# Graph layers that wait chunk by chunk for their edge batches, and expert weights split between the batches

**Trace summary.** How to read it: one execution, slowest core, us unless ns; L and a number is a source line. 1 busy time by engine, 2 the same in 40 slices (tenths; PEclk the granted TensorE clock), 3 DMA queues, 4 the chain that set the end, 5 groups by cost and what they waited for, 6 DMA issues and landing times. The chain is left out here.

```text
span 3848.8 us, 54533 instructions
## 1 busy us (share of the span) xinstructions
PE 3041.0 (79%) x18080; PEld 2742.6 (71%) x18081; DVE 2367.4 (62%) x5039; ACT 1547.4 (40%) x3141; POOL 1411.8 (37%) x921
## 2 busy tenths in 40 slices
PE   2454454200999994999959999999999999999888
PEld 2444453100888893888848988998998899899777
DVE  7999996520777886555565555455555545555457
ACT  2344442110444552333344444444444444444365
POOL 1577888888776774877810000000000000000000
PEclk9999998655999996999979999999999999999889
DMA  9877334684667665445264434343443433344110
GB/s 396 268 228 197 39 48 102 173 267 87 179 166 203 184 144 170 123 100 137 33 213 138 132 119 129 120 132 116 132 132 112 136 120 120 128 130 133 47 34 29
DMA packets 378074, 538.46 MB, mean 140 GB/s; under 512 B 125779, under 2 KB 283642, under 8 KB 374458
## 3 DMA queue, kind: packets, MB, share of 16 engines
q1 hardware_dynamic: 251076, 487.82, 37.2%
q0 software_dynamic: 119088, 19.33, 8.7%
q10 hardware_dynamic: 7750, 29.17, 2.0%
HBM read 398.99 MB, written 137.25 MB: 139 GB/s over the span
## 5 line engine op out<-in xcount | busy, mean ns | idle before, releaser
L506 POOL DMA_INDIRECT plane_w<-pair,slot x392 | 653.7, 1668 | 192.8 <-issue 128.5
L500 POOL DMA_INDIRECT plane_a<-pair,slot x392 | 625.5, 1596 | 265.4 <-issue 124.0
L607 PE MATMUL bank<-ring_hi,h_hi 128*128 128x448 f32 x1750 | 650.6, 372 | 51.0 <-DVE ring_lo L1718 45.6
L1718 DVE TENSOR_TENSOR ring_lo<-ring_lo,ring_hi 128x448 fp32r<-128x448 f32 x875 | 521.5, 621 | 223.7 <-ACT ring_hi L1119 223.4
L1119 ACT ACTIVATE ring_hi<-ring_lo 128x448 fp32r<-128x448 f32 x875 | 496.7, 576 | 379.3 <-PE bank L607 371.5
L607 PE MATMUL bank<-ring_lo,h_hi 128*128 128x448 f32 x1750 | 641.5, 367 | 0.0
L607 PE MATMUL bank<-ring_hi,h_lo 128*128 128x448 f32 x1750 | 641.3, 366 | 0.0
L554 POOL DMA_DIRECT2D v_lo<-gru_v x5 | 3.6, 724 | 1376.8 <-PE bank L607 1307.0
L607 PE MATMUL bank<-gring_hi,hs_hi 128*128 128x512 f32 (+2 forms) x700 | 261.3, 373 | 253.8 <-DVE gring_lo L1433 253.8
L607 PEld LDWEIGHTS bank<-ring_hi,h_hi 128*128 128x128 f32 x1750 | 330.2, 189 | 78.2 <-DVE h_lo L1785 43.6
L1736 DVE SCALAR_TENSOR_TENSOR gates_sb<-bank,bhh,gates_sb 128x448 f32<-128x448 f32 x70 | 47.9, 684 | 516.9 <-ACT gates_sb L1143 516.9
(11 more groups left out here) (353 smaller groups left out, 6753.3 us busy)
## 6 DMA issues: line engine op xcount, KB each, us to landing
ring_lo<-plane_w SPq DMA_DIRECT2D x175, 1120.0 KB, 5.4
gring_lo<-plane_a SPq DMA_DIRECT2D x50, 1280.0 KB
plane_a<-nat SPq DMA_DIRECT2D x25, 1600.0 KB, 43.7
plane_w<-nat SPq DMA_DIRECT2D x100, 400.0 KB
w_hl<-w_split SPq DMA_DIRECT2D x16, 2048.0 KB
part_in<-in_L_ffn_W SPq DMA_DIRECT2D x16, 1024.0 KB
w_split<-part_hi SPq DMA_DIRECT2D x16, 1024.0 KB
w_split<-part_lo SPq DMA_DIRECT2D x16, 1024.0 KB
```

Of the source, the lines that this page charges most:

```text
L500: g_.indirect_dma_start(out=plane, out_offset=bass.IndirectOffsetOnAxis(slot[:, t:t + 1], 0), in_=pair[:, k, t:t + 1], in_offset=None, com ...
L506: g_.indirect_dma_start(out=plane_w, out_offset=bass.IndirectOffsetOnAxis(slot[:, n:n + 1], 0), in_=pair[:, 0, n:n + 1], in_offset=None, c ...
L607: last = mm(ps, lhs[x], rhs[y], start=start and n == 0, stop=stop and n == 2)
L1718: V.tensor_tensor(ring_lo[:, t, :], ring_lo[:, t, :].bitcast(FP32), ring_hi[:, t % HS, :].bitcast(FP32), ALU.subtract).then_inc(lo_rdy, 1)
```

**Timings so far.**

- median of three runs (all: 3851.7, 3852.66, 3855.38): 3852.66 us
- span of the profiled execution: 3848.8 us
- TensorE busy: 3041.0 us (79%)
- VectorE busy: 2367.4 us (62%)
- ScalarE busy: 1547.4 us (40%)
- GpSimd busy: 1411.8 us (37%)

**Task.**

```python
_o = jnp.argsort(dst, stable=True)          # the inputs: edges come sorted by dst
src = src[_o]; dst = dst[_o]

ew  = clip(abs(edge_weight), 1e-6)          # graph block 1: two layers on |w|
deg = segment_sum(ew, col) + 1.0;  dis = rsqrt(deg)
for W, b, g, be in layers_1_and_2:
    xw  = h @ W
    agg = segment_sum((dis[row]*ew*dis[col])[:, None] * xw[row], col) + (dis*dis)[:, None]*xw
    h   = relu(layernorm(agg + b, g, be)) + h
# expert block 1: 8 experts (256 -> 1024 -> 256), top 2 per node
for i in range(5):                          # graph block 2: recurrent, on the signed w
    m   = h @ weight[i]
    agg = segment_sum(m[src] * edge_attr[:, None], dst)
    h   = gru_cell(agg, h, w_ih, w_hh, b_ih, b_hh)
# expert block 2: 2 experts chosen for all nodes
```

**Modification.**

- Edges are laid out batch by batch: batch b now holds the edges 1792*b to 1792*b + 1791 of the input's order, 14 in a row for each partition, where a partition held 392 in a row.
- From the smallest target of each batch a table `landed_by` is worked out on the chip: for every chunk of columns, how many stores must have landed. Layer 1 and the first recurrent layer wait for that number, chunk by chunk, and later layers for all.
- The expert weights are split in 32 parts of half the size, three per batch from batch 16 on, inside the compare loop.
- The normalisation of x moves to ScalarE, early in the batches, and the products of the recurrent weights go between the first batches. Layer 1's inputs are scaled tile by tile, the rounded part on ScalarE.
- 14 small operations that make `hit_hi` become two large ones.
- Of the stores to `plane_w`, 14 batches (18 before) come ahead of the experts, 6 (10) between their steps and 8 (0) after them.

```diff
-W1 = 18
-FB, FIRST_W = 13, 9
-BP, P0 = 18, 4
+W1, WM = 14, 20
+FB, B0, FIRST_W = 8, 3, 9
+I0, IP = 8, 6
-PW = WW // 2
-PARTS = 2 * X0
+PW = WW // 4
+PARTS = 4 * X0
...
@@ sync: edges, x, fill of the planes, weight parts
-            for tile, v in ((srci, "src"), (dsti, "dst"), (w, "edge_weight")):
-                rows = lambda lo, hi: a[v][lo * ET:hi * ET].rearrange("(p t) -> p t", t=ET)
-                sp.dma_start(tile[0:FULL, :], rows(0, FULL)).then_inc(edges_in, 16)
...
+            for tile, v in ((dsti, "dst"), (srci, "src"), (w, "edge_weight")):
+                by_batch = tile.rearrange("p (b g) -> p b g", g=G)
+                sp.dma_start(by_batch[:, 0:WHOLE, :], a[v][0:WHOLE * BE].rearrange("(b p g) -> p b g", p=EP, g=G)).then_inc(edges_in, 16)
...
             for n in range(FW * NT):
-                sp.wait_ge(scat_a, 16 * G * (n // FB + 1))
+                sp.wait_ge(placed, B0 + n // FB + 3)
...
-            sp.wait_ge(placed, NB + 2)
+            sp.wait_ge(v_ps, 4 * LAYERS)
             load_part(0)
             for n in range(PARTS):
...
-                sp.wait_ge(scat_a, 16 * G * (BP + n // 2))
                 sp.wait_ge(part_l, n + 1)
...
@@ sync: panels of layer 1 and of the first recurrent layer
-            sp.wait_ge(scat_a, 16 * ET)
+            sp.wait_ge(prepared, LIMITS)
             for q in range(2 * GCH):
                 c = q % GCH
+                if q < GCH:
+                    landed = sp.value_load(landed_by[0:1, c:c + 1], min_val=16 * G, max_val=16 * ET)
+                    sp.wait_ge(scat_a, landed)
+                    hold(sp)
+                if q == GCH:
+                    sp.wait_ge(scat_a, 16 * ET)
...
+            def wait_panels_w(c):
+                landed = sp.value_load(landed_by[0:1, GCH + c:GCH + c + 1], min_val=16 * G, max_val=16 * ET)
+                sp.wait_ge(scat_w, landed)
+                hold(sp)
...
-            sp.wait_ge(scat_w, 16 * ET)
+            wait_panels_w(0)
...
+            for c in range(1, GC):
+                wait_panels_w(c)
+                for r in range(RR):
+                    load_panel_w(0, c, r)
+            sp.wait_ge(scat_w, 16 * ET)
...
@@ gpsimd: stores to plane_w between and after the expert steps
-                for n in range(G * W1 + G * (NB - W1) * i // ST, G * W1 + G * (NB - W1) * (i + 1) // ST):
+                for n in range(G * W1 + G * (WM - W1) * i // ST, G * W1 + G * (WM - W1) * (i + 1) // ST):
                     scatter_w(n)
             scatter_result(ST - 2)
             scatter_result(ST - 1)
...
+            for n in range(G * WM, ET):
+                scatter_w(n)
...
@@ vector: compare, and the parts between the batches
-                for g in range(G):
-                    last = V.tensor_scalar(hit_hi[:, c, g, :], row[:, 0:NT], at(dhi, g), at(wabs, g), ALU.is_equal, ALU.mult)
-                last.then_inc(compared, 1)
+                over = lambda x: x[:, bass.ds(n * G, G)].rearrange("p (g a) -> p g a", a=1).to_broadcast([EP, G, NT])
+                link(V.tensor_tensor(hit_hi[:, c, :, :], row[:, 0:NT].rearrange("p (a k) -> p a k", a=1).to_broadcast([EP, G, NT]), over(dhi), ALU.is_equal))
+                V.tensor_tensor(hit_hi[:, c, :, :], hit_hi[:, c, :, :], over(wabs), ALU.mult).then_inc(compared, 1)
...
+            def compares_and_parts(i, turn, first):
+                for b in range(KB):
+                    n, more = 3 * b, 0 if first else IP
+                    compare(KB * i + b + 1, (b + 1) % KB, i + (b + 1) // KB, (n + more, turn + n // 2))
+                    rest_of_part(n + 1 + more, turn + (n + 1) // 2)
+                    place(KB * i + b, b % 2)
+                    rest_of_part(n + 2 + more, turn + (n + 2) // 2)
...
-            v.wait_ge(x_in, 32)
-            layernorm(res, res)
             v.wait_ge(deg_done, 1)
...
+            for t in range(NT):
+                v.wait_ge(x_scaled, NT + t + 1)
+                V.scalar_tensor_tensor(hs0_lo[:, t, :], res[:, t, :], dis[:, t:t + 1], hs0_hi[:, t, :].bitcast(FP32), ALU.mult, ALU.subtract).then_inc(hs_ready, 1)
```

More of the change, by code:

```diff
@@ L58 @@
 RR = NT // RB
+KEYS, LOWS, UNDERS, LIMITS, OFFSETS, DEGREES = range(1, 7)
 TOKEN_GROUPS = (0, 8, 16, 22, NT)
@@ L342, in load_part @@
             def load_part(n):
-                e, m = n // 2, n % 2
-                src = (a["L0_ffn_W1"][e, :, :], a["L0_ffn_W2"][e, :, :])[m]
-                k = (KD, H0 // 128)[m]
+                e, m = n // 4, n % 4
+                src = (a["L0_ffn_W1"][e, m % 2 * 128:m % 2 * 128 + 128, :], a["L0_ffn_W2"][e, m % 2 * 512:m % 2 * 512 + 512, :])[m // 2]
+                k = (1, 4)[m // 2]
                 sp.dma_start(part_in[:, n % 2, :].rearrange("p (k h) -> p k h", k=k), src.rearrange("(k p) h -> p k h", p=128)).then_inc(part_got[n % 2], 16)
-            sp.wait_ge(placed, NB + 2)
+            sp.wait_ge(v_ps, 4 * LAYERS)
             load_part(0)
             for n in range(PARTS):
[L351 to L354, removed]
                 if n + 1 < PARTS:
@@ L358, in _ @@
                     load_part(n + 1)
-                sp.wait_ge(scat_a, 16 * G * (BP + n // 2))
                 sp.wait_ge(part_l, n + 1)
                 for x, half in enumerate((part_hi, part_lo)):
-                    sp.dma_start(w_split[n // 2, x, n % 2 * (PW // PC):(n % 2 + 1) * (PW // PC), :, :].rearrange("c p n -> p c n"),
+                    sp.dma_start(w_split[n // 4, x, n % 4 * (PW // PC):(n % 4 + 1) * (PW // PC), :, :].rearrange("c p n -> p c n"),
                                  half[:, n % 2, :].bitcast(FP32).rearrange("p (c n) -> p c n", n=PC)).then_inc(part_kept[n % 2], 16)
-            for b in range(2):
-                sp.wait_ge(part_kept[b], 32 * X0)
+            sp.wait_ge(placed, NB + 2)
             for l in range(2):
@@ L437, in _ @@
             sp.wait_ge(nat_ready, NT)
+            for b in range(2):
+                sp.wait_ge(v_kept[b], 16 * ((LAYERS + 1 - b) // 2))
             sp.dma_start(whh, a["L1_gnn_w_hhT"].rearrange("(k p) g -> p k g", p=128)).then_inc(gru_in, 16)
+            sp.dma_start(v_lo[:, :, :].bitcast(FP32), gru_v[0:D, :].rearrange("(k p) g -> p k g", p=128)).then_inc(gru_in, 16)
             sp.dma_start(bih[:, :], a["L1_gnn_b_ihT"]).then_inc(gru_in, 16)
@@ L445, in load_chunks_w @@
                         load_panel_w(i, c, r)
-            with sp.Fori(0, LAYERS - 1) as i:
+            for c in range(1, GC):
[3 more added lines that the diff above has]
+            sp.wait_ge(scat_w, 16 * ET)
+            for r in range(RR):
+                load_panel_w(1, 0, r)
+            with sp.Fori(1, LAYERS - 1) as i:
                 load_chunks_w(i)
@@ L545, in _ @@
             scatter_result(ST - 1)
[L547 to L551, removed]
+            for n in range(G * WM, ET):
+                scatter_w(n)
+            with pool.Fori(1, LAYERS) as i:
                 pool.wait_ge(gates, 2 * GC * i + 1)
@@ L571, in _, with products_v @@
             last.then_inc(keyT_ps, 1)
+            def products_v(i):
+                n = 4 * i
+                for m in range(KD):
+                    for lo, hi in ((0, 512), (512, 768)):
+                        if n >= 4:
+                            pe.wait_ge(v_out, n - 3)
+                        for k in range(KD):
+                            last = mm(bank[4 + n % 4][:, 0:hi - lo], wt_sb[:, i, k, m * 128:(m + 1) * 128], wih[:, k, lo:hi], start=(k == 0), stop=(k == KD - 1))
+                        last.then_inc(v_ps, 1)
+                        n += 1
+            pe.wait_ge(vw_in, 16 * (1 + LAYERS))
+            products_v(0)
+            pe.wait_ge(prepared, UNDERS)
+            pe.wait_ge(keyT_sb, 1)
+            mm(bank[3][:, 0:2 * GCH * NB], ones[:, :], under.rearrange("p c b -> p (c b)"), start=True, stop=True).then_inc(keyT_ps, 1)
             def sum_batch(n, c):
@@ L584, in sum_batch @@
                 last.then_inc(summed, 1)
-            with pe.Fori(0, NB // 2) as i:
+            products_v(1)
+            for i in range(2):
+                for b in range(2):
+                    sum_batch(2 * i + b, b)
+                products_v(2 + i)
+            for b in range(2):
+                sum_batch(4 + b, b)
+            products_v(4)
+            with pe.Fori(3, NB // 2) as i:
                 for b in range(2):
@@ L589, in _ @@
             mm(ps_deg, zeros[:, 0:128], zeros[:, 0:NT], start=False, stop=True).then_inc(deg_done, 1)
[L591 to L601, removed]
             def product(ps, lhs, rhs, start, stop):
@@ L927, in _, with keep_v @@
             act.dma_start(key_rows.rearrange("(c t) p -> t c p", c=4), keyT[:, :, :]).then_inc(keyT_out, 16)
+            def keep_v(i):
+                if i >= 2:
+                    act.wait_ge(v_kept[i % 2], 16 * (i // 2))
+                n = 4 * i
+                for m in range(KD):
+                    for lo, hi in ((0, 512), (512, 768)):
+                        act.wait_ge(v_ps, n + 1)
```

(98 more changed lines are left out.)

126 lines of the change are left out of this document (48 added, 78 removed).

**Estimate beforehand.** GpSimd's stores would become the limit ahead of the experts: 92 us from their earlier start plus 15 us in their stage sum to 107 us, or 140 without slower stores; 118 was taken, predicting 3735 us, range 3680 to 3795.

**Effect.** Run time went down by 3.2%.

The changed kernel took 3729.81 us (median of four runs, 3727.56 to 3734.45) against 3853.54 us for the kernel before in the same comparison: a ratio of 0.9684, 95% interval 0.9672 to 0.9695, or 3.2% faster. The profiled execution has a span of 3729.2 us. The forecast was 3735 us.

What follows compares the result with a forecast made beforehand.

Steps and rivals of the forecast that it cites:

- The end of layer 1: Layer 1, following the edge stores chunk by chunk, would be over near 1010 us instead of 1185, 175 us earlier.
- The last store: GpSimd's last indirect store before layer 1 ends, slowed by weight parts and panels, would land near 990 us.
- The start: Loading edges in runs of 14, and x ahead of the plane's fill, would cost some 25 us (estimate).
- VectorE's part: In the edge stage, splitting of weight parts moves into VectorE's loop, 37 us, and hit_hi, 83 us, shrinks.
- The degrees: Known when the compares end, near 680 us (estimate); four chunks can run by then, two wait for batches 27 and 28.
- GpSimd as the next limit: GpSimd, owing 177 stores after the magnitudes, done near 1397 us, lets the experts start about 92 us earlier, not 175.
- The pace of the stores: GpSimd's stores between the magnitudes and the experts' tokens would take about 2.3 us each.
- Both of the forecast's marks: Last store near 990 us in the changed kernel; experts' token read near 1489 us in the kernel before.
- The expert stage: With GpSimd full and TensorE at 93% between the expert steps, 56 fewer stores give perhaps 15 us.
- The last 112 stores: Stores left behind the experts would fit behind the first recurrent chunks, four batches each.
- The other side: Stores into neighbouring columns collide, 588 taking 0.5 us more each, 290 us together, about 4025 us; slower given 0.04.
- The sum: Whole kernel: 107 us gained, or 140 if the stores don't slow; 118 taken.

**Why the prediction was right, and which terms were off.**

**What the change does.** Before, layer 1 could begin only when all 392 indirect stores of edges had landed, and did at 952.7 us. Since the edges come sorted by target, a batch of the new layout fills few columns, and layer 1 follows the stores chunk by chunk. It starts at 651.7 us and ends shortly after the last store. The decisive run is the one with this full wait alone put back: 3861.9 us, no faster than the kernel before, although all other parts of the change were in it. The chunk waits of layer 1 are worth 132 us, as much as the whole gain. This, layer 1 running beside the stores, is the main cause of the measured time. The rest of the change costs before it gives: with the full wait layer 1 started 47 us later than before the change (999.8 us), and 30 us came back in and behind the expert stage.

**The end of layer 1, forecast 175 us earlier, came 149 us earlier.** The first product of layer 2 starts at 1043.8 us instead of 1192.5. The mechanism was right: TensorE waits 146 us in layer 1 for edge batches, before its fifth and sixth chunks, and the last chunk ends 35 us behind the last store (20 in the forecast). The last store was put near 990 us and was issued at 1007.9, 66 us later than before (942.2). Three parts of that could be told apart. The start is 22 us later (146.3 us against 123.9); of this the loads in runs of 14 are 4 us, and the rest, with x read ahead of the fill, was not taken apart. The reading of panels beside the stores is 19 us, as putting the full wait back showed. What remains, some 24 us, fits the traffic beside the compares, with 45 stores to the plane in 100 us beside 252 GB/s and 51 beside 37, and it shows as waits for the batch ahead to land: 33.5 us in all before, 60.5 with the full wait put back, 73.6 in the changed kernel. No run took it away; with the weight parts put behind the batches the last store came 6 us sooner. VectorE's part came out as read: the splitting took 39 us in its loop, `hit_hi` 29 instead of 83. The degrees were known at 636 us, not near 680, which gave nothing: with the splitting put behind the batches layer 1 started 110 us later and the kernel took 3734.2 us, the same time.

**GpSimd as the next limit, forecast 92 us for the experts' start, measured 87.** The prediction said that the 175 us of layer 1 would not be kept, because GpSimd had only 23.6 us to spare ahead of the tokens and still owed 177 stores. This is what happened: the read of the first tokens moved from 1505.6 to 1418.9 us, and TensorE waits 68.9 us for it. With three batches fewer ahead of the experts the read came at 1353 to 1360 us, with GpSimd now waiting 35 to 42 us for the indices: 145 to 152 us earlier than before the change, all that layer 1 had gained. So the limit was GpSimd's stores and not the latency of the read. That 92 lies so near is luck in part, for two errors cancelled. The pace of the stores was right: from the last store to the magnitudes to the token read the changed kernel made the 177 in 411 us, 2.32 us each, where 2.3 had been forecast. But that last store came 18 us later than forecast, and the read in the kernel before had been put near 1489 us, from stores that were thought done near 1465, where it came at 1505.6, with the last of these stores issued at 1480.5. Both of the forecast's marks were too early, by 22 and 17 us, and their difference held.

**The expert stage, forecast 15 us, was worth about 30.** From the first token turned to the last it took 387 us instead of 411, and the first recurrent product followed it 34 us later instead of 41. TensorE was idle for 7% of that stage, some 29 us, and the prediction took half of it without a reason; this was the term that it had too small. With 140 stores between the steps again, the stage took 412 us, so the 56 stores explain the whole difference. Put side by side, the profiles show where the cost begins:

| stores between the steps | 84 | 98 | 112 | 126 | 140 | 196 |
|---|---|---|---|---|---|---|
| first token turned to last turn, us | 387.3 | 386.5 | 387.1 | 393.9 | 411.7 | 513.3 |
| GpSimd waits for the experts' results, us | 101.2 | 65.1 | 36.5 | 9.1 | 8.4 | 4.8 |

Up to 112 stores are free, since they fill GpSimd's waits. When these are used up, every store is paid in full: the last 56 lengthen the stage by 102 us, 1.81 us each, where one takes GpSimd 1.55 us and a gap of 0.30. With 196 the whole kernel took 3879.2 us, 149 us more than with 84.

**The last 112 stores, forecast to cost nothing, cost nothing.** They run beside the first recurrent layer until 2063 us, and from the first recurrent product to the end both kernels take 1885 us. With the full wait put back in front of that layer the kernel took 3955.8 us, 226 us more.

**The other side.** The way to a slower kernel, near 4025 us, was that stores into neighbouring columns would collide and take 0.5 us more each. With the edges laid out as before the change the 392 stores took 840 us, with the new layout 842, layer 1 waiting for all of them in both; so there is no such cost.

**The sum.** By TensorE's marks, the first token turned came 90.7 us earlier (1421.7 against 1512.5), the stage gave 23.5, the way from it to the first recurrent product 6.4 and what follows lost 1.0: 119.6 us between the two spans, and 123.7 between the medians. The forecast of 118 us was picked between two sums, 107 with the stores slowed by traffic and 140 without, and no reason stood beside the choice. The stores did slow down, so 107 was the sum to go by; by the spans it was 13 us short: the expert stage gave 15 us more than its term, the others 2 less. That 118 came nearer than either sum is luck.

**What was left over.** The change put GpSimd's stores where they nearly fit. With 12 batches ahead of the experts instead of 14, 7 between their steps instead of 6 and 9 behind instead of 8, the kernel took 3681.5 us, 0.9544 of the time before. The split of the expert weights between the batches can be undone without loss (3734.2 us).

**What to carry to other kernels.**

When a wait for everything is split into waits for parts, look at once for the engine that did the work in its shadow: its remaining queue caps the gain, and the new best split of its work has to be found again. A queue of small indirect stores was free here as long as its engine still waited for other results (up to 112 stores in the expert stage) and cost up to 1.8 us a store beyond; count the idle time of the engine in each stage and fill that, and no more. And if the input is sorted, batches laid out in its order let a consumer start on the first parts, at the price of a small table of limits.

**What the runs showed of the hardware.**

The stores slow down beside other traffic. One indirect store of 128 values kept GpSimd busy for 1.55 us in the plain case, with 0.3 us between two. In stretches of 100 us of the edge stage GpSimd made 51 to 55 of them, to both planes together, beside 0 to 47 GB/s, but 42 to 50 beside 237 to 308 GB/s. The kernels let each batch wait until the one ahead has landed, since two of them can add to the same cell; those waits came to 73.6 us in the changed kernel and 33.5 before. The Trainium skill, in "DMA: Bandwidth & Descriptors", section "Rules for kernel authors", says why such a wait is needed: an accumulating DMA reads its destination and writes it later, and a write that lands in between is lost. No run here left the wait out.

TensorE's granted clock was 1.00 from 390 to 590 us in the kernel before and 0.50, which is 1.2 GHz, in the changed one. In both the engine had much the same small products to do (1208 and 1192 of them); why the clock differs was not tested. The products of 128x25 took 388 ns in both. VectorE was busy for 96 to 97 of every 100 us there either way, so no cost shows. Where layer 1 resumed after a wait of 69 us, the clock was 0.51 from 869 to 875 us and 1.00 from 875 to 880, and a product took 0.63 us in the first of these stretches and 0.39 in the second.

The recurrent layers did not run at the same pace in all profiles. At a granted clock of 1.00 and with the same code, the stretch from 2400 to 3400 us held 4827 to 4903 products, and from the first recurrent product to the end it took 1885 us in the kernels before and after, 1894 us with 14 batches ahead and 10 between the steps, and 1907 us with 11 and 9. Some records may be missing, but the times differ too. The profile of the kernel with layer 1's full wait put back is the slowest of its ten runs, 3877.2 us against a median of 3861.9, and took 1897 us there. The cause stays open, and differences of under 20 us behind the experts between two profiles say little.
